# Attention values one step behind the scores instead of two, in a decoder layer on one core

**Profiler page.** The page is one execution under the profiler, slowest core; times in us unless marked ns, Lnnn a source line. Parts: engine busy times, 40 slices in busy tenths (PEclk is TensorE's granted clock), DMA queues, the critical chain, the costliest instruction groups (busy, mean ns, idle before and its releaser), DMA issues.

```text
span 301.5 us, 7152 instructions
## 1 busy us (share of the span) xinstructions
PE 249.1 (83%) x2687; PEld 173.8 (58%) x2687; DVE 182.1 (60%) x472; ACT 124.3 (41%) x263; POOL 128.3 (43%) x184
## 2 busy tenths in 40 slices
PE   4799998958999989887989629999999999960840
PEld 4555477837788777766545515666666656630620
DVE  1599458656687799793678401445544677750790
ACT  2412259674655774763845012333333333300041
POOL 8900003571000104717867600455555555552790
PEclk9999999995899999999999956999999999995885
DMA  7999995600000000375522234344444443103951
GB/s 217 335 342 348 351 216 105 204 1 2 2 4 2 2 5 3 107 235 182 181 72 107 105 90 123 92 143 140 141 135 123 137 132 103 55 4 113 350 181 52
DMA packets 37407, 39.52 MB, mean 131 GB/s; under 512 B 5075, under 2 KB 35199, under 8 KB 37376
## 3 DMA queue, kind: packets, MB, share of 16 engines
q1 hardware_dynamic: 33536, 30.66, 35.5%
q0 software_dynamic: 3840, 8.43, 8.0%
HBM read 27.49 MB, written 13.68 MB: 137 GB/s over the span
## 4 chain that ended last, share of the span: by engine, by line
PE 51%; DVE 23%; ACT 6%; DMA 6%; issue 5%; POOL 4%; SPq 3%; POOLq 0%; DVEq 0%
PE psum L771 15%; PE psum L789 6%; PE psum L753 5%; DVE region_w L1001 4%; PE psum L524 4%; DVE negmax L997 4%; PE psum L667 3%; POOL sorted_rows L1380 3%; SPq L400 3%; PE psum L572 2%; DMA region_q<-in_ctx_dram 2%; PE psum L781 2%; PE psum L649 2%; PE psum L685 2%; PE psum L654 2%
## 5 line engine op out<-in xcount | busy, mean ns | idle before, releaser
L1409 POOL DMA_INDIRECT routed_rows<-region_w,dest x48 | 47.5, 989 | 53.8 <-DVE region_w L1100 46.5
L771 PE MATMUL psum<-big,region_o 128*64 x192 | 48.3, 396 | 0.0
L1088 DVE TENSOR_TENSOR region_w<-psum,region_w 128x256 f32<-128x256 f32 x24 | 10.2, 425 | 46.4 <-ACT region_w L1280 46.4
L1275 ACT ACTIVATE region_o<-psum,nw 128x256 f32<-128x256 f32 x48 | 20.2, 471 | 40.8 <-PE psum L753 40.8
L1380 POOL DMA_INDIRECT sorted_rows<-region_v,row_i x32 | 31.8, 993 | 9.8 <-issue 7.8
L771 PEld LDWEIGHTS psum<-big,region_o 128*64 128x64 f32 x192 | 25.0, 140 | 15.4 <-issue 5.5
L773 PE MATMUL psum<-big,region_o 128*64 128x256 f32 x128 | 32.8, 401 | 0.0
L1145 ACT ACTIVATE region_w<-psum 128x512 f32<-128x512 f32 x35 | 19.5, 596 | 22.9 <-PE psum L685 20.0
L789 PE MATMUL psum<-big,region_o 128*64 x96 | 24.9, 382 | 1.0 <-DVE region_o L1091 1.0
L997 DVE TENSOR_REDUCE negmax<-psum 128x16 f32<-128x1024 f32 x16 | 19.5, 1217 | 10.2 <-PE psum L667 10.2
L753 PE MATMUL psum<-ident,region_q 128*128 128x128 f32 x96 | 17.1, 305 | 8.4 <-DMA region_q<-sorted_rows 8.4
(11 more groups left out here) (208 smaller groups left out, 587.0 us busy)
## 6 DMA issues: line engine op xcount, KB each, us to landing
big<-in_L_ffn_w_dram SPq DMA_DIRECT2D x3, 2560.0 KB, 20.1
region_q<-sorted_rows SPq DMA_DIRECT2D x64, 64.5 KB
big<-routed_rows SPq DMA_DIRECT2D x8, 512.0 KB, 7.2
big<-in_L_ffn_w_dram SPq DMA_DIRECT2D x3, 768.0 KB, 8.1
sorted_rows<-fill SPq DMA_DIRECT2D x1, 2064.0 KB, 25.4
region_q<-sorted_rows SPq DMA_DIRECT2D x16, 129.0 KB
big<-in_L_ffn_w_dram SPq DMA_DIRECT2D x3, 512.0 KB, 6.1
res<-in_x_dram SPq DMA_DIRECT2D x2, 512.0 KB, 4.7
```

The source lines that it names most:

```text
L771: mm(gu[0:HT, n * GU:(n + 1) * GU], xT_b[:, c, n * P:n * P + HT], big[:, c * GU:][:, bass.ds(at[n], GU)], start=(c == 0), stop=(c == KC - ...
L1409: g.indirect_dma_start(routed_rows[:, :], bass.IndirectOffsetOnAxis(ap=dest[:, slot, n:n + 1], axis=0), y_e[slot][:, n, :], None, bounds_c ...
```

**Timings so far.**

| what | before |
|---|---|
| median of the timed runs | 303.03 us |
| profiled execution, its own time | 303.91 us |
| profiled execution, span | 301.5 us |
| mean granted TensorE clock | 0.928 of full |
| PE busy | 249.1 us (83%) |
| DVE (VectorE) busy | 182.1 us (60%) |
| ACT (ScalarE) busy | 124.3 us (41%) |
| POOL (GpSimd) busy | 128.3 us (43%) |
| VectorE's first maximum of scores starts | 65.82 us |
| VectorE's last maximum of scores starts | 130.56 us |

**Computes.**

```python
# cross-attention: b=16, n=64 queries, 64 context rows, 32 heads of 8
q = rope(x @ Wq); k, v = split(ctx @ Wkv); k = rope(k)
w = softmax(einsum('bqhd,bkhd->bhqk', q, k) / sqrt(8))
attn = einsum('bhqk,bkhd->bqhd', w, v)
x = layernorm(x + attn @ Wout + bout)
# then: h = rmsnorm(x) * norm_w; 4 best of 32 experts per token by h @ router_w.T;
# out = layernorm(x + x + routed experts(h) + shared expert(h))   (the layer's residual and the expert part's own)
```

**Modification.**

`PV_LAG` goes from 2 to 1, so the values of sequence b are multiplied in step b + 1, where its probabilities are transposed, and after those transposes rather than at the start of the step. The loop has 17 steps in place of 18, and everything counted from the end of a tile comes one step earlier. On TensorE the spreading, ranks and transposes of the normed tokens now stand directly behind the scores, and the values behind the probabilities' transposes. On ScalarE, `o_out` moves from the head of its step to behind the exponential of the sequence of that step. VectorE's program keeps its order within a step, and the banks follow the new step numbers.

```diff
--- before.py
+++ after.py
@@ -297,7 +297,7 @@
         end_of_piece = lambda i: PIECES[i][-1] + 1
         tiles_of_piece = lambda i: slice(start_of(i), end_of_piece(i))
         tokens_of = lambda i: slice(start_of(i) * P, end_of_piece(i) * P)
-        T_LAG, PV_LAG = 1, 2
+        T_LAG, PV_LAG = 1, 1
         STEPS = B + PV_LAG
         out_at = lambda tile: PV_LAG + 2 * tile + 1
         def after_piece(lag):
@@ -308,12 +308,11 @@
                   turned=after_piece(4), scored=after_piece(4), ranked=after_piece(5), place=after_piece(5), sends=after_piece(6))
         def due(name, s):
             return [i for i, at in enumerate(AT[name]) if at == s]
-        idle_sum = lambda s: 6 + (s - 4) // 2 % 2
+        idle_sum = lambda s: 6 + (s - PV_LAG - 2) // 2 % 2
+        ends_tile = lambda s: s > PV_LAG and (s - PV_LAG) % BT == BT - 1
         for s in range(STEPS):
             if s < B:
                 group(("S", s), "V", 0, RT)
-            if s > PV_LAG and s % 2 == 1:
-                group(("O", (s - PV_LAG) // 2), "A", 6 + (s - PV_LAG) // 2 % 2)
             for tile in due("spread", s):
                 group(("inv", tile), "V", 6 + tile % 2)
             for i in due("ranked", s):
@@ -323,6 +322,8 @@
             if 0 <= s - T_LAG < B:
                 for u in range(KC * (s - T_LAG), KC * (s - T_LAG) + KC):
                     group(("T", u), "A", 4 + u % 2)
+            if ends_tile(s):
+                group(("O", (s - PV_LAG) // 2), "A", 6 + (s - PV_LAG) // 2 % 2)
             for i in due("y", s):
                 group(("y", i), "V", idle_sum(s))
             for i in due("scored", s):
@@ -668,8 +669,6 @@
                                      qpe[rows, g, s].rearrange("p l s -> p (l s)"), kbd[rows, g, :, s * S:(s + 1) * S],
                                      start=True, stop=True, tile_position=(RROWS * j, 0))
                     complete(ins, ("S", s))
-                if s >= PV_LAG:
-                    values(s - PV_LAG)
                 for tile in due("spread", s):
                     spread_inverse(tile)
                 for i in due("ranked", s):
@@ -685,6 +684,8 @@
                             ins = tr(ps(("T", u))[:, k * P:(k + 1) * P],
                                      probs[(s - T_LAG) % 2][:, (KC * k + g) * P:(KC * k + g + 1) * P], ident[:, :])
                         complete(ins, ("T", u))
+                if s >= PV_LAG:
+                    values(s - PV_LAG)
                 for i in due("y", s):
                     projected(i)
                 for i in due("scored", s):
@@ -1232,8 +1233,6 @@
                 for t in PIECES[i]:
                     normalise(t).then_inc(x2_ready, 1)
             for s in range(STEPS):
-                if s > PV_LAG and s % 2 == 1:
-                    o_out((s - PV_LAG) // 2)
                 for i in due("ranked", s):
                     ranks_out(i)
                 for i in due("turned", s):
@@ -1244,6 +1243,8 @@
                 if s < B:
                     act.wait_ge(*READ[("S", s)])
                     a.activation(probs[s % 2], probs[s % 2], ACT.Exp).then_inc(probs_ready, 1)
+                if ends_tile(s):
+                    o_out((s - PV_LAG) // 2)
                 for i in due("scored", s):
                     logits_out(i)
                     weigh(i)
```

**Effect.** Slower: a run takes 1.8% more time than it did.

The changed kernel takes 309.31 us (median; 308.22 to 310.14) beside 303.3 us for the kernel before (now the median of four runs, 302.79 to 307.66): slower, ratio 1.0179 with a 95% interval of 1.0139 to 1.0219. Ratios here are those of executions in the faster of the two states in which a kernel runs, so they are not quite the quotients of the medians. The profiled execution took 309.14 us, its span is 306.8 us, 5.3 more than before. Busy times of the engines hardly moved, so the loss is waiting.

The account below looks back on a forecast made before the run. VectorE and the single set of score banks were taken to bound the kernel. 6 us lost in the loop, plus 1.2, less 3.4, gave about 4 us slower, taken as 3: 306.0 us, range 303.2 to 308.2.

Parts of the forecast that it names:

- VectorE's inverse would wait about 1.4 us for the copy: In steps that end a tile, VectorE's inverse waits for ScalarE's copy, now behind the exponential: 1.06 + 0.36 us, about 1.4.
- The loss by kind of step: Loop steps: 2 and 4 lose about 1.0 us each; 6, 10, 14 lose 0.5, 1.4, 1.4; 8 and 12 about 0.
- some tenths in plain steps, about 0.6 us in all: TensorE's values, waiting for two copies of the transposes, delay the next scores in plain steps: about 0.6 us in all.
- The end: Last subtraction to loop's end: 12.4 us becomes 9, so 3.4 come back, 1.2 of it paid earlier by the moved projection.
- The last step: After the loop: of about 4 us lost at its end, later waits may take up some, so 3 us is taken.
- The strongest way to the other side: Waits fall mostly into slack the timeline hides and the shorter tail passes on in full: 301.5 us; faster given 0.12.

**Why the prediction had the right direction and too small a size.**

The forecast was 306.0 us, slower, range 303.2 to 308.2. The measured 309.31 us lies above the range; the kernel lost about 6 us where 3 were forecast.

The main cause is that the change puts two waits into the steps, each enough by itself for most of the loss. VectorE's inverse of a tile's denominators waits for ScalarE's copy of the tile, which now follows the exponential: 1.39 us in nearly every step that ends a tile. And TensorE waits in its own step for the exponential and for the copies of the transposes before it can multiply the values, with projection, logits and next scores queued behind. The stretch from the first maximum of scores to the last routing of the loop took 79.65 us before and 85.4 in the changed kernel. With the copy put back ahead of the exponential it took 83.4; with TensorE freed (transposes and values reading ones) and the copy left behind, 83.6; with both waits gone, 77.5. Each wait alone thus costs about 6 us and both 7.9; with the falls of TensorE's clock taken off, which differ from trace to trace, I estimate 4.2 us for the copy's wait, 5.8 for TensorE's and 7.2 for both. The copy's wait does not need the shorter lag: it comes from the copy's place behind the exponential.

- That VectorE's inverse would wait about 1.4 us for the copy, since the exponential stands ahead of it: right. The trace has 1.39 us in five of the loop's seven tiles, 1.66 and 1.40 in the others. The move of the copy alone, made in the kernel before, gave 310.16 us beside 304.62.
- The loss by kind of step: right for the steps that end a tile. From one maximum to the next, steps 2 and 4 took 0.93 and 1.02 us more than steps 3 and 5 of before, in the same role (1.0 forecast); step 6 took 0.48 more (0.5), step 10 1.36 more (1.4), steps 8 and 12 0.16 and 0.17 more (0), and step 14 1.35 more than step 11 of before (1.4).
- The term of the sum that was mis-sized: "some tenths in plain steps, about 0.6 us in all" for values that wait for copies. Steps 3 and 5 alone, against steps 4 and 6 of before, lost 1.81 and 0.73 us, 2.5 in all. The wait that the forecast named was small: values waited 0.21 to 0.54 us for a copy in a step, and not at all in step 3. The spreading of the inverses, now at the head of TensorE's step, waited 1.32 us for the inverse that had itself waited for the copy; transposes, values and the next scores stood behind it, and VectorE idled 2.74 us for those scores in step 3 and 1.65 in step 5. With the spreading alone put back behind the values this idling fell to 0.26 us in each (though the whole kernel took 313.67 us, since other steps then waited for the spreading). In step 3 the granted clock fell as well, to half (1.2 of 2.4 GHz), after TensorE's wait of 1.32 us: transposes took 1.52 us there and 1.04 in step 5 (below). About 1.1 us of the 2.5 go with that fall.
- The end: "9 us" from the last subtraction to the end of the loop, with 3.4 us given back. The trace has 9.5 (151.18 less 141.64), so 2.9 came back. Close.
- The last step, from "about 4 us slower at the loop's end" to 3 because "later waits may take up" some: nothing was taken up. The loop ended 5.7 us later, GpSimd's first late row went out 5.7 us later (166.54 against 160.85), and a transpose at the start of the experts began 5.8 us later (185.88 against 180.11). The mis-sized term, 1.9 us too small, and this 1 us together make up nearly all of the 3 us by which the forecast fell short.
- The strongest way to the other side, slack that swallows the waits and a shorter tail that gives 301.5 us, is near what the kernel with both waits gone took: 301.68 us. It needed the waits to be absent, not absorbed, and that the figures nearly agree is partly luck, as that kernel also routes tokens otherwise.

TensorE's granted clock from 78 us in the changed kernel (stretch; us, PE busy (x), PEclk, DMA share, GB/s):

```profile
78.00:80.00 2.00, 1.42 (x13) 0.98 0.00 0
80.00:82.00 2.00, 2.00 (x45) 0.50 0.00 0
82.00:84.00 2.00, 2.00 (x55) 0.67 0.03 8
84.00:86.00 2.00, 1.75 (x71) 1.00 0.00 0
```

The kernel before had full clock there from 78 us on, and the half clock from 68 to 76. With the copy put back, and with both waits gone, the clock was full from 74 to at least 92 us. With TensorE freed and the copy left behind the exponential, a second fall came as well, later (86 to 90 us), again behind a wait of 1.32 us of the spreading for the inverse, and VectorE then idled 2.78 us for the scores:

```profile
86.00:88.00 2.00, 2.00 (x14) 0.66 0.00 0
88.00:90.00 2.00, 2.00 (x59) 0.50 0.00 0
```

```profile
91.08 1.23 DVE L997 TENSOR_REDUCE negmax<-psum 128x16 f32<-128x1024 f32 x1 [2.78 <-PE psum L668]
```

With the spreading put back behind the values, VectorE waited for the copy as in the change, and there was no such fall. But the same wait also passed without a fall, in step 5 of the change (1.31 us) and in step 3 of the kernel with TensorE freed, so what causes the fall is not shown. It explains about 1 us of step 3 in the change, by the difference to step 5, and not the loss as a whole: over the whole span the mean granted clock was 0.942 after the change and 0.928 before.

The Trainium skill ("Perfetto Trace Analysis", Optimization Strategy) advises to find the gaps of the engine in question and the semaphore that ends each. The trace of the changed kernel agrees so far as its gaps of 1.39 us name the copy; taking that copy's delay away moved the stretch by only 1.9 us, because the next gap lay directly behind.

**What to carry to other kernels.**

One step of lag less in a software pipeline takes a step off its end (the way from the last subtraction to the end of the loop was 2.9 us shorter here), but each handoff that used to span a step boundary becomes a wait inside the step; add them up along every engine's queue, with what stands behind the waiting instruction. Where two chains of about the same length end in a step, undoing one shows little (1.9 of 7.9 us here), and doing one alone shows most of it (5.9 of 7.9); only the run with both removed gives the price of each. A small instruction, such as a 0.37 us copy, costs by its place in the queue: ahead of the exponential it was done when its consumer came, behind it the consumer waited, and that move alone took the kernel from 304.62 to 310.16 us.

**What was not expected.**

That the two waits would cover each other to so large a part: 5.9 and 6.1 us alone, 7.9 together. That the spreading put behind the values would cost another 4 us (313.67 us against the change's 309.31), since the spreading then stands behind the ranks, which wait for the routing, and VectorE waited 3.07 us for it in one step. And that a gap of 1.32 us on TensorE was followed by some 3 us at the half clock, while the kernel before, and the kernels with the copy put back or with both waits gone, kept the full clock at that place.
